# Three tables instead of five gathered for the last step of a recommendation tower, and gather ids in two transfers

## The chip, the core and the metric

The kernel runs on one core of a Trainium2 chip. The metric is the time of one execution on the device, in microseconds (us); lower is better. The core has five engines that run their own instruction streams and meet at semaphores: PE (matrix products, with weight loads shown apart as PEld), DVE (vector), ACT (scalar), POOL (which here issues the gathers) and SP (which issues the other transfers). Sixteen DMA engines move the data.

## The reference

For each of 2048 samples, 26 rows are looked up in 26 tables of width 128. With the bottom vector of the sample that makes 27 vectors; the products of all pairs of them (351), followed by the bottom vector, go through a small network with one output.

```python
e = jnp.stack([tbl_0[ids[:, 0]], tbl_1[ids[:, 1]], ..., tbl_25[ids[:, 25]]], axis=1)
all_emb = jnp.concatenate([bottom_output[:, None, :], embeddings], axis=1)
gram = jnp.einsum('bfd,bgd->bfg', all_emb, all_emb)
z = gram[:, _TRIU_I, _TRIU_J]
h = jnp.concatenate([z, r_bottom_output], axis=1)
h = jnp.maximum(h @ W_top1 + b_top1, 0.0)
h = jnp.maximum(h @ W_top2 + b_top2, 0.0)
y = h @ W_top3
```

Tables 0, 20, 21 and 25 have 1000 rows, 1 to 5 and eight others 1250, eight of the rest 12500 and one 125000. All numbers are fp32.

## The kernel before

The batch is cut into 8 steps of 256 samples, each of two tiles ("slots") of 128 samples. A step must bring 27 vectors per sample into embT, with the width of 128 on the partitions. There are two ways for a table.

Seventeen tables (GATHERED) are gathered: for each slot and table POOL issues one indirect DMA that brings 128 rows into emb (L269). They come in five groups per slot, four of four tables and one of one. PE transposes a group into a PSUM bank of a ring of three (transpose_group, L331) and ACT copies it to embT (copy_out, L439). In the text T(slot, j) is such a group. POOL may gather into a group's place again when PE has transposed it in the step before (the wait at L267).

Nine tables (OH: 1, 2, 3, 4, 5, 0, 20, 21, 25, numbered m=0 to 8) are kept whole in SBUF, in two parts, table_hi and table_lo, whose sum is the table. DVE makes a one-hot matrix of the step's ids (make_onehot, L523) and PE multiplies the table with it (read_table, L297): 20 products for a table of 1250 rows, 16 for one of 1000. In the text A(m) is such a read. SP loads these tables and their ids. In step 0, ACT rounds each table as it lands to table_hi (L461), and DVE subtracts (split_lo, L536) to get table_lo.

In the last step some of these nine, the "late" ones (late_tables, L58), are gathered instead: LAST_LATE = 5, so m=4 to 8. POOL issues their gathers ahead of time, one table (two slots) at the end of each of the steps 1 to 5 (gather_late, L254 and L276 to L281), into the staging buffer of the tables, which is free by then. PE transposes the rows in the last step instead of reading the table (transpose_late, L301).

The order on PE in a step is written out (L391 to L418): A(0), pairs of the last tile of the step before, A(1), its first layer, A(2), then T(0,0), A(3), T(0,1), A(4), T(0,2), A(5), T(0,3), A(6), T(0,4), A(7), A(8), T(1,0), T(1,1), the pair products of slot 0 (gram, L342: 256 small matmuls, in the text gram 0), T(1,2), second layer of the tile before (L387), transposed pairs (L350), T(1,3), first layer of slot 0 (L354, L358), T(1,4), gram of slot 1 (gram 1), second layer of slot 0. After gram, DVE transposes the result (L545) and ACT packs it (L444, L447).

SP issues in order: all ids of the gathers (L209), row_ids, a small constant that DVE needs for the one-hots, then per table m its one-hot ids and its rows in two parts (load_table); from m=4 on it waits until a staging buffer is free. The bottom vectors of step 0 come behind table 2, the weights behind the last table. POOL waits for s_ids, then starts its gathers.

Of the kernel before, what the change touches and what calls it, by code (L numbers as in the profile page):

```python
# [10 lines left out]
TILES = BATCH // P  # L11
PAIR = 2
# [9 lines left out]
STAGES = 4  # L22
GATHERED = [f for f in range(N_TABLES) if f not in ONE_HOT]

FIRST_LATE, LAST_LATE = 0, 5
LAST_GATHERED = max(FIRST_LATE, LAST_LATE)
SLOTS = [-1] + GATHERED + OH
N_ROWS = 1 + len(GATHERED)
# [70 lines left out]
def dlrm_tower(nc, bottom, ids, oh_ids, tables, oh_tables, row_ids, w1_pairs, w1_bottom, b1, w2, b2, w3, y):  # L99
# [4 lines left out]
    with ctx:  # L104
        def sb(name, shape, dt=fp32):
            return ctx.enter_context(nc.sbuf_tensor(name, shape, dt))
# [4 lines left out]
        def sem(name):  # L111
            return ctx.enter_context(nc.semaphore(name))

        NG = len(GATHERED)
        ids_sb = sb("ids_sb", [P, TILES, NG + LAST_GATHERED], mybir.dt.uint32)
# [18 lines left out]
        row_ids_sb = sb("row_ids_sb", [ROWS_PER_BLOCK, len(BLOCK_KINDS), MAX_BLOCKS])  # L134
# [9 lines left out]
        gram_ps = ps("gram_ps", [P, QUAD, QUAD])  # L144
        mlp_ps = [ps(f"mlp_ps{i}", [P, 512]) for i in range(2)]

        s_ids = sem("ids_loaded")
        s_bot = [sem(f"bottom_loaded_{s}") for s in range(PAIR)]
        s_bot_in = sem("bottom_in_embT")
        s_const = sem("row_ids_loaded")  # L150
# [25 lines left out]
        def made(step, m):  # L176

            if step == 0 or m > 1:
                return (NOH + 1) * step + m + 2
            return (NOH + 1) * step + (3 if m == 0 else 1)
# [3 lines left out]
        @block.sync  # L187
        def _(sp):
            def load_bottom(step, slot):
                t = step * PAIR + slot  # L190
                sp.dma_start(botT[:, slot, :], bottom[:, t * P:(t + 1) * P]).then_inc(s_bot[slot], 16)

            def load_oh_ids(step, m):
                sp.dma_start(oh_ids_sb[:, m, :], oh_ids[step:step + 1, m, :].to_broadcast([P, MB])).then_inc(s_oh_ids[m], 16)

            def reload_oh_ids(step, m):
                if step < STEPS and m not in late_tables(step):
                    if m not in late_tables(step - 1):
                        sp.wait_ge(s_oh, made(step - 1, m))
                    load_oh_ids(step, m)  # L200

            def load_table(m):

                n = OH_BLOCKS[m]
                rows = oh_tables[m].rearrange("(p n) d -> p n d", n=n)
                for part in (slice(0, WIDE), slice(WIDE, ROWS_PER_BLOCK)):
                    sp.dma_start(staged[m % STAGES][part, 0:n, :], rows[part]).then_inc(s_tab[m % STAGES], 16)

            sp.dma_start(ids_sb[:, :, :], ids).then_inc(s_ids, 16)  # L209
            sp.dma_start(row_ids_sb[:, :, :], row_ids).then_inc(s_const, 16)  # L210
            for m in range(NOH):
                if m not in late_tables(0):
                    load_oh_ids(0, m)
                if m >= STAGES:
                    sp.wait_ge(s_hi, m - STAGES + 1)
                    sp.wait_ge(s_oh, made(0, m - STAGES))
                load_table(m)
                if m == 2:
                    for slot in range(PAIR):
                        load_bottom(0, slot)  # L220
            sp.dma_start(w1z_sb[:, :, :], w1_pairs.rearrange("(k p) n -> p k n", p=KP)).then_inc(s_w, 16)
            sp.dma_start(w1b_sb[:, :], w1_bottom).then_inc(s_w, 16)
            sp.dma_start(w2_sb[:, :, :], w2.rearrange("(k p) n -> p k n", p=P)).then_inc(s_w, 16)
            sp.dma_start(w3_sb[:, :], w3.to_broadcast([P, H2])).then_inc(s_w, 16)
            sp.dma_start(b1_sb[:, :], b1).then_inc(s_w, 16)
            sp.dma_start(b2_sb[:, :], b2.to_broadcast([P, H2])).then_inc(s_w, 16)

            for m in (1, 0):
                reload_oh_ids(1, m)
            for step in range(STEPS):  # L230
                if step > 0:

                    sp.wait_ge(s_bot_in, (step - 1) * PAIR + 2)
                    sp.wait_ge(s_m1, NT1 * ((step - 1) * PAIR + 2))
                    load_bottom(step, 1)
                for m in range(2, NOH):
                    reload_oh_ids(step + 1, m)
                for m in (1, 0):
                    reload_oh_ids(step + 2, m)
                if step + 1 < STEPS:  # L240
                    sp.wait_ge(s_bot_in, step * PAIR + 1)
                    sp.wait_ge(s_m1, NT1 * (step * PAIR + 1))
                    load_bottom(step + 1, 0)
            sp.wait_ge(s_rows, 1)
            sp.dma_start(y.rearrange("(t p) o -> t (p o)", p=P), y_rows[:, :]).then_inc(s_out, 16)
            sp.wait_ge(s_out, 16)

        @block.gpsimd
        def _(pool):
            pool.memset(ident[:, :], 0.0).then_inc(s_id0, 1)  # L250
            pool.wait_ge(s_id0, 1)
            pool.affine_select(out=ident[:, :], in_=ident[:, :], compare_op=ALU.not_equal, fill=1.0,
                               base=0, pattern=[[-1, P]], channel_multiplier=1).then_inc(s_ident, 1)
            def gather_late(step, m):  # L254
                for slot in range(PAIR):
                    row = len(GATHERED) + m - (NOH - LAST_GATHERED)
                    pool.indirect_dma_start(
                        out=late_emb[:, m - (NOH - LAST_GATHERED), slot, :], out_offset=None, in_=tables[row],
                        in_offset=bass.IndirectOffsetOnAxis(ap=ids_sb[:, step * PAIR + slot, row:row + 1], axis=0),
                    ).then_inc(s_late[m], 16)  # L260

            pool.wait_ge(s_ids, 16)
            for step in range(STEPS):
                for slot in range(PAIR):
                    for j in range(GROUPS):
                        if step > 0:
                            pool.wait_ge(s_fill, filled(step - 1, ("T", slot, j)))  # L267
                        for row, _ in group_features(j):
                            pool.indirect_dma_start(  # L269
                                out=emb[:, slot, row, :], out_offset=None, in_=tables[row],  # L270
                                in_offset=bass.IndirectOffsetOnAxis(ap=ids_sb[:, step * PAIR + slot, row:row + 1], axis=0),
                            ).then_inc(s_emb[slot][j], 16)
                    if step == 0 and slot == 0:
                        for m in late_tables(0):
                            gather_late(0, m)
                late = late_tables(STEPS - 1)  # L276
                if 0 < step <= len(late):
                    if step == 1:

                        pool.wait_ge(s_oh, made(0, NOH - 1))  # L280
                    gather_late(STEPS - 1, late[step - 1])  # L281
# [348 lines left out]
```

## Time and profile before

| | us |
|---|---|
| median of 3 runs (384.08 to 385.0) | 384.29 |
| the profiled execution | 384.77 |
| its span, first to last instruction | 383.0 |
| PE busy (matmuls) | 339.7 |
| POOL busy | 274.2 |
| DVE busy | 216.8 |
| ACT busy | 148.7 |

The profile is of one execution. The times of instructions are counted from the start of its span. For an instruction, the idle time of its engine just before it is given with what ended it: another engine's instruction, a DMA, or "issue", in which the engine waited for nothing that the profile shows. PE's granted clock is given as a share of full speed: 1.00 is 2.4 GHz, 0.50 is 1.2 GHz. POOL's busy time leaves out the gaps between two gathers, which the profile books as "issue".

### The profile page before, as it was taken

The page shows a single profiled execution, that of the slowest core. Times are in us where ns is not written, and L with a number is a line of the kernel's source. Part 1 is how long each engine was busy: PE and PEld are TensorE (multiplying, and loading weights), DVE is VectorE, ACT ScalarE, POOL GpSimd, SP SyncE. Part 2 cuts the span into 40 slices and gives each one's busy share as a digit, 9 for nine tenths or more (in the row PEclk, how much of TensorE's full clock was granted, in tenths as well). Part 3 has the DMA queues.
Part 4 walks back from the last instruction along what each step waited for, and adds up shares of the span by engine and source line. Part 5 has one row for each costly group of instructions (what it writes and reads, how often), then busy time and mean ns, then how long its engine had stood idle before and what let it go on. Part 6 is the DMA issues. An engine that isn't in the chain of part 4 may idle for free.

```text
span 383.0 us, 14085 instructions
## 1 busy us (share of the span) xinstructions
PE 339.7 (89%) x6295; PEld 315.4 (82%) x6295; DVE 216.8 (57%) x145; ACT 148.7 (39%) x291; POOL 274.2 (72%) x288
## 2 busy tenths in 40 slices
PE   0677768999999999999999999999999998995796
PEld 0667657998889978998889988999789987893695
DVE  4799652587446944778436953769425864330211
ACT  1456431344414443444423433344423534136232
POOL 5788777777777777777777777777777777777600
PEclk9999999999999999999999999999999999999889
DMA  6999932244223433244222432234232222222200
GB/s 163 253 249 250 296 78 72 64 106 99 66 69 83 106 87 69 55 108 102 65 74 84 96 95 70 56 102 104 69 75 62 76 52 51 62 59 51 55 0 3
DMA packets 24150, 35.72 MB, mean 93 GB/s; under 512 B 6484, under 2 KB 18020, under 8 KB 24136
## 3 DMA queue, kind: packets, MB, share of 16 engines
q0 software_dynamic: 9024, 18.50, 19.8%
q1 hardware_dynamic: 15112, 17.05, 17.5%
q8 instruction: 7, 0.11, 0.1%
q14 instruction: 7, 0.06, 0.0%
HBM read 35.52 MB, written 0.01 MB: 93 GB/s over the span
## 4 chain that ended last, share of the span: by engine, by line
PE 56%; POOL 23%; issue 9%; DVE 4%; DMA 4%; ACT 3%; POOLq 0%; DVEq 0%
PE ring L297 23%; POOL emb L269 22%; PE gram_ps L342 10%; PE mlp_ps L358 10%; PE ring L331 4%; PE mlp_ps L387 3%; PE mlp_ps L354 3%; DMA emb<-tbl,ids_sb 3%; DVE onehot L523 2%; PE ring L350 1%; DVE gramT L545 1%; ACT embT L439 1%; ACT pairs L447 1%; DMA ids_sb<-ids 1%; ACT gramT L444 1%
## 5 line engine op out<-in xcount | busy, mean ns | idle before, releaser
L269 POOL DMA_INDIRECT emb<-tbl,ids_sb x272 | 264.1, 971 | 84.5 <-issue 78.0
L523 DVE TENSOR_TENSOR onehot<-oh_ids_sb,row_ids_ps 125x2560 fp32r<-125x2560 int32 (+1 forms) x67 | 173.2, 2595 | 42.5 <-PE ring L297 34.4
L297 PE MATMUL ring<-onehot,table_hi 125*128 125x256 f32 x614 | 158.8, 297 | 21.0 <-DVE table_lo L536 19.0
L297 PE MATMUL ring<-onehot,table_lo 125*128 125x256 f32 x614 | 152.0, 285 | 0.0
L439 ACT COPY embT<-ring 128x256 f32<-128x256 f32 (+2 forms) x152 | 93.1, 675 | 140.2 <-PE ring L297 104.6
L297 PEld LDWEIGHTS ring<-onehot,table_hi 125*128 125x128 f32 x614 | 119.1, 194 | 25.3 <-issue 16.7
L297 PEld LDWEIGHTS ring<-onehot,table_lo 125*128 125x128 f32 x614 | 119.3, 194 | 0.2
L545 DVE STREAM_TRANSPOSE gramT<-gram_ps 128x864 f32<-128x864 f32 x16 | 17.3, 1083 | 102.3 <-PE gram_ps L342 102.3
L342 PE MATMUL gram_ps<-embT 128*27 128x27 f32 x4096 | 53.3, 195 | 8.2 <-issue 2.9
L342 PEld LDWEIGHTS gram_ps<-embT 128*27 128x27 f32 x4096 | 44.6, 105 | 18.1 <-issue 15.9
L358 PE MATMUL mlp_ps<-pairsT,w1z_sb 117*128 117x128 f32 x384 | 51.6, 278 | 0.1
L331 PE MATMUL ring<-ident,emb 128*128 128x128 f32 x272 | 43.7, 280 | 6.8 <-DMA emb<-tbl,ids_sb 6.6
L358 PEld LDWEIGHTS mlp_ps<-pairsT,w1z_sb 117*128 117x128 f32 x384 | 47.6, 195 | 0.3 <-ACT pairsT L439 0.3
L331 PEld LDWEIGHTS ring<-ident,emb 128*128 128x128 f32 x272 | 31.7, 143 | 9.0 <-issue 6.9
L452 ACT ACTIVATE h_sb<-mlp_ps,b_sb 128x128 f32<-128x128 f32 x64 | 23.5, 367 | 29.9 <-PE mlp_ps L358 29.9
L387 PE MATMUL mlp_ps<-w_sb,h_sb 128*128 128x256 f32 x128 | 31.1, 386 | 0.0
L387 PEld LDWEIGHTS mlp_ps<-w_sb,h_sb 128*128 128x128 f32 x128 | 23.1, 190 | 2.8
L354 PE MATMUL mlp_ps<-botT,w1b_sb 128*128 128x128 f32 x128 | 23.4, 286 | 0.0
L444 ACT COPY gramT<-gramT 128x169 f32<-128x169 f32 x16 | 5.5, 345 | 39.9 <-DVE gramT L545 39.2
L354 PEld LDWEIGHTS mlp_ps<-botT,w1b_sb 128*128 128x128 f32 x128 | 18.5, 195 | 0.0
L550 DVE TENSOR_TENSOR h_sb<-mlp_ps,b_sb 128x256 f32<-128x256 f32 x16 | 6.8, 425 | 15.4 <-PE mlp_ps L387 15.4
L461 ACT CAST table_hi<-staged 125x1280 fp32r<-125x1280 f32 (+1 forms) x9 | 10.7, 1187 | 11.2 <-DMA staged<-tbl 11.2
(26 smaller groups left out, 76.2 us busy)
## 6 DMA issues: line engine op xcount, KB each, us to landing
oh_ids_sb<-oh_ids SPq DMA_DIRECT2D x67, 128.0 KB, 3.2
emb<-tbl,ids_sb POOLq DMA_INDIRECT x272, 2.5
staged<-tbl SPq DMA_DIRECT2D x5, 560.0 KB
staged<-tbl SPq DMA_DIRECT2D x4, 448.0 KB
botT<-bottom SPq DMA_DIRECT2D x16, 64.0 KB
w1z_sb<-w_pairs SPq DMA_DIRECT2D x1, 702.0 KB
w_sb<-w SPq DMA_DIRECT2D x1, 512.0 KB
staged<-tbl SPq DMA_DIRECT2D x5, 65.0 KB
```

Of the source, the lines that this page charges most:

```text
L269: pool.indirect_dma_start(out=emb[:, slot, row, :], out_offset=None, in_=tables[row], in_offset=bass.IndirectOffsetOnAxis(ap=ids_sb[:, ste ...
L297: last = pe.matmul(out, part[:, OH_AT[m] + b, :], onehot[m % 2][:, b, :], start=(b == 0 and part is table_hi), stop=(b == n - 1 and part i ...
L331: last = pe.transpose(ring[bank_of(entry)][:, i, :], emb[:, slot, row, :], ident[:, :])
L342: last = pe.matmul(gram_ps[s * QUAD:s * QUAD + N_FEAT, q, 0:N_FEAT], e, e, start=True, stop=True)
L354: pe.matmul(mlp_ps[n % 2][:, 0:P], w1b_sb[:, n * P:(n + 1) * P], botT[:, slot, :], start=True, stop=False)
L358: last = pe.matmul(mlp_ps[n % 2][:, 0:P], w1z_sb[:, k, n * P:(n + 1) * P], pairsT[:, k, :], start=False, stop=(k == KT - 1))
L387: last = pe.matmul(mlp_ps[0][:, 0:H2], h1_sb[:, k, :], w2_sb[:, k, :], start=(k == 0), stop=(k == NT1 - 1))
L439: nc.scalar.copy(out, src).then_inc(s_free, 1)
L452: nc.scalar.activation(h1_sb[:, n, :], mlp_ps[n % 2][:, 0:P], ACT.Relu, bias=b1_sb[:, n:n + 1]).then_inc(s_h1, 1)
L461: nc.scalar.copy(table_hi[:, OH_AT[m]:OH_AT[m] + n, :], staged[m % STAGES][0:ROWS_PER_BLOCK, 0:n, :]).then_inc(s_hi, 1)
L523: made_it = nc.vector.tensor_tensor(out=onehot[m % 2][:, 0:n, :], in0=oh_ids_sb[0:ROWS_PER_BLOCK, m, :].unsqueeze(1).to_broadcast([ROWS_PE ...
L545: nc.vector.transpose(gramT[:, 0:N_FEAT, 0:QUAD], gram_ps[:, :, 0:N_FEAT].rearrange("p q g -> p g q")).then_inc(s_gT, 1)
```

## The change

LAST_LATE goes from 5 to 3. The late tables are then m=6, 7 and 8, gathered at the end of steps 1, 2 and 3; m=4 (table 5, 1250 rows) and m=5 (table 0, 1000 rows) are read by PE in the last step too, with one-hots by DVE and ids by SP. The ids of the gathers have 20 columns instead of 22 and come in two transfers: the two tiles of step 0 first, the other 14 tiles behind table 2, with a semaphore of their own for which POOL waits ahead of step 1. row_ids are issued behind the first table's one-hot ids instead of ahead of them.

```diff
-FIRST_LATE, LAST_LATE = 0, 5
+FIRST_LATE, LAST_LATE = 0, 3
...
-        s_ids = sem("ids_loaded")
+        s_ids = sem("first_ids_loaded")
+        s_more_ids = sem("more_ids_loaded")
...
-            sp.dma_start(ids_sb[:, :, :], ids).then_inc(s_ids, 16)
-            sp.dma_start(row_ids_sb[:, :, :], row_ids).then_inc(s_const, 16)
+            sp.dma_start(ids_sb[:, 0:PAIR, :], ids[:, 0:PAIR, :]).then_inc(s_ids, 16)
             for m in range(NOH):
                 if m not in late_tables(0):
                     load_oh_ids(0, m)
                 if m >= STAGES:
                     sp.wait_ge(s_hi, m - STAGES + 1)
                     sp.wait_ge(s_oh, made(0, m - STAGES))
+                if m == 0:
+                    sp.dma_start(row_ids_sb[:, :, :], row_ids).then_inc(s_const, 16)
                 load_table(m)
                 if m == 2:
+                    sp.dma_start(ids_sb[:, PAIR:TILES, :], ids[:, PAIR:TILES, :]).then_inc(s_more_ids, 16)
                     for slot in range(PAIR):
                         load_bottom(0, slot)
...
             pool.wait_ge(s_ids, 16)
             for step in range(STEPS):
+                if step == 1:
+                    pool.wait_ge(s_more_ids, 16)
```

## Rows read from the trace of the kernel before

**Rows 1.** The page: gathers on POOL (count, busy us, mean ns, idle); GB/s by fortieths.

```profile
GB/s 163 253 249 250 296 78 72 64 106 99 66 69 83 106 87 69 55 108 102 65 74 84 96 95 70 56 102 104 69 75 62 76 52 51 62 59 51 55 0 3
...
L269 POOL DMA_INDIRECT emb<-tbl,ids_sb x272 | 264.1, 971 | 84.5 <-issue 78.0
```

**Rows 2.** The chain of waits that ended last: start, us, what.

```profile
0.74 2.37 DMA ids_sb<-ids
...
360.38 2.48 DMA emb<-tbl,ids_sb
```

**Rows 3.** The timeline of POOL: start, us, instruction, idle before and its releaser.

```profile
42.05 1.78 POOL L269 DMA_INDIRECT emb<-tbl,ids_sb  x1 [0.30 <-issue]
44.14 0.94 POOL L269 DMA_INDIRECT emb<-tbl,ids_sb  x1 [0.30 <-issue]
...
361.63 0.95 POOL L269 DMA_INDIRECT emb<-tbl,ids_sb  x1 [0.30 <-issue]
```

**Rows 4.** The timeline of PE: T(1,1) in step 0; places in steps 4 to 7.

```profile
46.29 0.65 PE L331 MATMUL ring<-ident,emb 128*128 128x128 f32 x4 [0.53 <-DMA emb<-tbl,ids_sb]
...
197.07 0.47 PE L297 MATMUL ring<-onehot,table_hi 125*128 125x256 f32 x1
...
231.41 0.60 PE L331 MATMUL ring<-ident,emb 128*128 128x128 f32 x4
...
240.77 0.47 PE L297 MATMUL ring<-onehot,table_hi 125*128 125x256 f32 x1
...
299.71 0.60 PE L331 MATMUL ring<-ident,emb 128*128 128x128 f32 x4
...
304.94 0.60 PE L331 MATMUL ring<-ident,emb 128*128 128x128 f32 x4
...
330.52 0.47 PE L297 MATMUL ring<-onehot,table_hi 125*128 125x256 f32 x1
```

**Rows 5.** The timeline of PE in the last step: T(0,1), T(0,3), T(1,0), T(1,1), T(1,3).

```profile
344.67 0.60 PE L331 MATMUL ring<-ident,emb 128*128 128x128 f32 x4
...
346.59 0.66 PE L331 MATMUL ring<-ident,emb 128*128 128x128 f32 x4
...
348.96 0.62 PE L331 MATMUL ring<-ident,emb 128*128 128x128 f32 x4
352.96 1.11 PE L331 MATMUL ring<-ident,emb 128*128 128x128 f32 x4 [3.39 <-DMA emb<-tbl,ids_sb]
...
362.98 1.11 PE L331 MATMUL ring<-ident,emb 128*128 128x128 f32 x4 [1.99 <-DMA emb<-tbl,ids_sb]
```

**Rows 6.** Stretches of five grams: length, PE and PEld busy, clock, DMA share, GB/s.

```profile
224.60:228.34 3.74, 3.36 (x256) 2.80 (x256) 1.00 0.32 89
235.68:239.13 3.45, 3.15 (x256) 2.69 (x256) 1.00 0.45 106
279.85:283.90 4.05, 3.60 (x256) 2.94 (x256) 1.00 0.37 92
...
354.00:357.91 3.91, 3.67 (x256) 3.26 (x256) 0.73 0.20 50
368.86:371.13 2.27, 2.27 (x256) 2.23 (x256) 1.00 0.00 0
```

**Rows 7.** Waits of PE over the whole span: us in total, times, longest.

```profile
PE gram_ps L342 <- issue: 2.9, 2, 1.7
PE ring L297 <- DVE onehot L523: 1.4, 6, 0.5
```

**Rows 8.** Timelines of SP, DVE and ACT in step 0, columns as in rows 3.

```profile
1.20 0.36 SPq L210 DMA_DIRECT2D row_ids_sb<-row_ids  x1
...
3.27 0.18 DVE L561 COPY row_ids_ps<-row_ids_sb 125x20 f32<-125x20 f32 x1 [0.58 <-DMA row_ids_sb<-row_ids]
...
9.44 1.26 ACT L461 CAST table_hi<-staged 125x1280 fp32r<-125x1280 f32 x1 [7.42 <-DMA staged<-tbl]
...
41.80 1.22 DVE L536 TENSOR_TENSOR table_lo<-staged,table_hi 125x1024 fp32r<-125x1024 f32 x1
```

## The prediction

> **What bounds the kernel now.** I read the costliest groups first. The gathers on POOL are the longest entry: 272 instructions, and the idle time ahead of them is put down to issue, not to another engine [rows 1]. Next the timeline of POOL: from 44 us on the gathers follow each other without a break, (361.63 - 44.14) / 254 = 1.25 us apart, from the gather at 44.14, the 28th, to the last, the 282nd (272 for the steps, 10 for the late tables) [rows 3]. So POOL is a fixed queue of 1.25 us pieces, and any wait for data moves with the number of pieces ahead of it.
>
> Then the timeline of PE, step by step. A step without late gathers needs 34 x 1.25 = 42.5 us of POOL, one with a pair of late gathers 45.0. PE's own step is 240.77 - 197.07 = 43.70 us in step 4 [rows 4]. POOL therefore falls behind by 1.3 us in each of steps 1 to 5, from a lead that step 0 left. The lead is gone in step 5: steps 5 and 6 together take 330.52 - 240.77 = 89.75 us where two of step 4 are 87.40 [rows 4], and step 6 has a short wait for gathered rows. In the last step PE has less to read and is ahead: it waits 3.39 us for group T(1,1) and 1.99 us for T(1,3) [rows 5]. The chain of waits agrees: it runs through POOL to the gather that starts at 360.38 and lands 2.48 us later, at 362.86; T(1,3) starts at 362.98 [rows 2, 5]. So the end is set by POOL's 281st gather and by what PE does after it. Last the grams (256 small matmuls each) with their granted clock: 3.45 us in step 4, 4.05 in step 5, 2.27 for the last one, which runs after all gathers have ended; the first gram of the last step has 0.73 of the clock, behind the 3.39 us of idling [rows 6].
>
> **Four gathers less.** LAST_LATE 5 to 3 takes tables m=4 and m=5 from the gathers, two slots each: 4 x 1.25 = 5.0 us less on POOL. The remaining pairs run at the ends of steps 1, 2 and 3; steps 4 and 5 have none. T(1,3)'s last gather moves from 360.38 to 355.4 and lands at 357.9; T(1,1) lands at 347.9; the last gather of all has landed at 359.1 (356.6 + 2.5).
>
> **Steps 5 and 6.** With POOL 2.5 us earlier in step 5 and 5.0 us in step 6 nothing is late there, and I take step 4's 43.70 for both: 89.75 - 87.40 = 2.35 us won. About 1 us of it is waiting, the rest the slower grams (4.05 against 3.45 [rows 6]): same work, same clock, but after the wait PE stands elsewhere against the rhythm of the gathers, and I read the difference so. If the grams stay slow, 1.2 us of it is not won. PE enters step 7 at 328.17.
>
> **Two tables read in the last step.** T(0,1) comes 14.15 us after the start of a step (344.67 - 330.52 [rows 4, 5]), now at 342.32. Before, T(0,1) to T(0,3) took 346.59 - 344.67 = 1.92 us with two late tables transposed in between; with the same two tables read it took 304.94 - 299.71 = 5.23 us in step 6 [rows 4, 5]. That is +3.31 us on PE, and T(0,3) is at 347.55. From there to T(1,0) 348.96 - 346.59 = 2.37 us [rows 5], and 1.1 us for the two groups of four transposes (one takes up to 0.60 [rows 4]): gram 0 starts at 351.0, where it now starts at 354.00. T(1,1)'s data landed 2.5 us before PE comes to it, so the 3.39 us wait is gone. These 3.31 us are covered by that wait; without it they would be on the path in full. DVE has two more one-hots to make and SP two more id transfers of 128 KB for them, in step 6. They stand where they stand in every other step, and PE's waits for one-hots sum to 1.4 us in six places of the whole run [rows 7]; I cost them at nothing, at most 0.5 us (the longest of those). SP's bottom transfer is queued behind the two added waits, but waits longer for PE's products itself.
>
> **After gram 0.** In step 4 gram 0 to T(1,3) took 231.41 - 224.60 = 6.81 us, T(1,3) to gram 1 235.68 - 231.41 = 4.27 us [rows 4, 6]. T(1,3) is ready for PE at 357.8 and landed at 357.9, a tie; gram 1 starts at 362.2. Before, T(1,3) to gram 1 took 368.86 - 362.98 = 5.88 us: T(1,3) itself 1.11 against 0.60 us, at a clock that fell while PE idled [rows 4 to 6]. PE no longer idles there, so 1.6 us of cold work go too. Gram 1 runs after the last landing, so 2.27 us, to 364.45. It ended at 371.13. What follows does not change: the span ends 383.0 - 371.13 = 11.87 us later, at **376.3**, 6.7 us less. Counted from POOL it is 5.0 + 1.6 = 6.6, the same.
>
> **The ids in two transfers.** The first part is 20 KB, the rest 143 KB behind table 2. The transfer of 176 KB landed 2.37 us after issue [rows 2]; that of row_ids, 10 KB, some 2.07 us after (1.20 to 3.27 [rows 8]). So POOL starts about 0.3 us earlier; between 0 and 2.37 us, and I take 0.3. It does not reach the end: gathers that run beside DVE's subtractions for table_lo are stretched until these end (42.05 lasts 1.78 us beside 41.80 to 43.02 [rows 3, 8]), so DVE, not the first gather, sets where POOL stands when step 0 is over. The Trainium skill, "DMA: Bandwidth & Descriptors", Rules for kernel authors, speaks against the split: small transfers should be coalesced, as under 64 KB one pays mostly overhead. By it the first part would gain nothing and the second pay once more; the two landings above agree so far that an eighteenth of the bytes saves only 0.3 us.
>
> What can matter more is table 0. ACT rounds it when it lands, at 9.44 [rows 8], and DVE and PE run from there through step 0. As many issues stand ahead of it as before (row_ids and the one-hot ids change places), but 156 KB less: at the 250 GB/s of these slices [rows 1] up to 0.6 us earlier, or nothing if its issue decides. The 143 KB come back later in the full stretch, 0.6 us, and one more issue of 0.4, in front of table 3 and the bottom inputs: 0 to 1.0 us, as PE then waits for them or not. And PE waits 0.53 us in step 0 for T(1,1), whose data come through the same loaded queues [rows 4]. Range for step 0: 1.0 us less to 1.0 us more; I take nothing, since T(1,1) holds what table 0 may give. The wait that POOL has before step 1 is over long before (45 us). A shift in step 0 also moves PE against the gathers; two grams of a step could grow from 3.74 + 3.45 to 8.1 us [rows 6], but each growth moves PE on by as much, so in sum no more than one gather's 1.25 us; at best 0.4 us less.
>
> **Rivals.** (a) Step 0 gains too: table 0 and T(1,1) come earlier, PE and POOL by up to 1.0 us: 376.6. For it: fewer bytes ahead. Against: 0.53 us of waiting for T(1,1). (b) Only POOL's share comes, 5.0 us, because grams stay slow or the clock falls again in the last step: 379.3. (c) The change does not do what it says: gathers become fewer, but POOL stands still for as long elsewhere (stretched gathers in step 0, emb buffers not yet free). Then T(1,3) lands at 362.9 as now and only the cold work goes, 1.6 us: 382.7. Against: nowhere does POOL wait for PE by more than its usual gap [rows 1]. (d) Slower: the loop of PE changes by two pairs of branches, and PE stops for its instructions. It did so in two places of step 0, 2.9 us in sum [rows 7], and in no later step. If that came back in each of the seven others, 7 x 2.9 = 20.3 us, less the 6.7: 397.9. It decides from 1 us a step on. The Trainium skill, "Runtime: NRT & Kernel Launch", Instruction fetch mechanics, states that a taken branch to a page that is not held forces a fetch; by it every step could stall. The trace shows no such stall after step 0, so the loop is held now, and the change makes it shorter.
>
> **How the numbers follow.** The profiled execution took 384.77 us, 1.77 beyond its span; the median of the runs shown is 384.29, 0.48 less. The forecast is 376.3 + 1.77 = 378.1 on its scale, less 0.48: **377.6 us**. Chances: forecast 0.60, (a) 0.18, (b) 0.13, (c) 0.05, (d) 0.04. The range, 375.8 to 380.0, reaches from (a) with 0.8 us to spare for the unknown of step 0 to (b) with 0.7. A measurement of this kernel can tell about 0.3%, 1.2 us. (c) at 382.7 lies near that bound; half of it, 0.03, I give to no change, 0.93 to faster, 0.04 to slower.
>
> **What would show it.** Right: 278 gathers 1.25 us apart, the last starting near 356.6; steps 5 and 6 as long as step 4; in the last step no wait for gathered rows over 0.5 us, full clock from T(1,1) to gram 1, and gram 1 near 362. Wrong: a wait of 1 us or more before T(1,1) or T(1,3); grams of 4 us in steps 1 to 4; PE waiting for one-hots of m=4 or m=5 in the last step; table 3 rounded later than DVE wants it; table 0 rounded far from 9.4 us.

## The result, and the profile after

The changed kernel takes 381.38 us (median of 12, 379.96 to 383.61) where the kernel before, beside it, takes 384.01 (12, 381.37 to 385.0): 0.995 of the time, 95% interval 0.9929 to 0.9972. That is faster by 0.5%; 377.6 was forecast, so 3.8 us are missing, and the time lies above the range. The profiled execution took 381.9 us with a span of 380.1.

The page of after: the chain of waits by engine, and the gathers, which answer [rows 1]. In the kernel before, POOL had 23% of that chain and PE 56%.

```profile
PE 75%; POOL 8%; DVE 6%; issue 5%; ACT 4%; DMA 2%; DVEq 0%; POOLq 0%
...
L274 POOL DMA_INDIRECT emb<-tbl,ids_sb x272 | 263.2, 968 | 84.0 <-issue 76.8
```

The timeline of POOL (start, us, instruction, idle before and its releaser): first and last gather, which answer [rows 3].

```profile
2.90 1.10 POOL L274 DMA_INDIRECT emb<-tbl,ids_sb  x1 [1.43 <-DMA ids_sb<-ids]
...
355.27 0.94 POOL L274 DMA_INDIRECT emb<-tbl,ids_sb  x1 [0.30 <-PE ring L311]
```

The timeline of ACT: table 0 is rounded, as in [rows 8].

```profile
7.57 1.26 ACT L466 CAST table_hi<-staged 125x1280 fp32r<-125x1280 f32 x1 [5.55 <-DMA staged<-tbl]
```

POOL does what was forecast and a little more: the last gather starts at 355.27 where 356.6 was worked out. Table 0 comes 1.87 us earlier than in [rows 8]. Now the timeline of PE, which answers [rows 4, 5]: step 0 from T(1,1) to its end, the beginnings of steps 1, 5, 6 and 7, and in the last step gram 0, T(1,3) and gram 1.

```profile
45.70 0.65 PE L336 MATMUL ring<-ident,emb 128*128 128x128 f32 x4 [1.25 <-DMA emb<-tbl,ids_sb]
46.29 1.50 PE L347 MATMUL gram_ps<-embT 128*27 128x27 f32 x97
48.64 1.82 PE L347 MATMUL gram_ps<-embT 128*27 128x27 f32 x128 [0.85 <-issue]
52.92 0.42 PE L347 MATMUL gram_ps<-embT 128*27 128x27 f32 x31 [2.47 <-issue]
53.27 1.12 PE L336 MATMUL ring<-ident,emb 128*128 128x128 f32 x4
56.11 0.98 PE L355 MATMUL ring<-ident,pairs 128*117 128x128 f32 x3 [1.72 <-ACT pairs L452]
...
62.69 2.53 PE L347 MATMUL gram_ps<-embT 128*27 128x27 f32 x166
66.58 1.30 PE L347 MATMUL gram_ps<-embT 128*27 128x27 f32 x90 [1.36 <-issue]
67.81 3.22 PE L392 MATMUL mlp_ps<-w_sb,h_sb 128*128 128x256 f32 x8
70.69 0.47 PE L302 MATMUL ring<-onehot,table_hi 125*128 125x256 f32 x1
...
245.77 0.47 PE L302 MATMUL ring<-onehot,table_hi 125*128 125x256 f32 x1
...
289.74 0.47 PE L302 MATMUL ring<-onehot,table_hi 125*128 125x256 f32 x1
...
333.98 0.47 PE L302 MATMUL ring<-onehot,table_hi 125*128 125x256 f32 x1
...
356.67 2.33 PE L347 MATMUL gram_ps<-embT 128*27 128x27 f32 x256
...
361.73 0.60 PE L336 MATMUL ring<-ident,emb 128*128 128x128 f32 x4
...
365.99 2.34 PE L347 MATMUL gram_ps<-embT 128*27 128x27 f32 x256
```

And the waits of PE, as in [rows 7]:

```profile
PE gram_ps L347 <- issue: 4.7, 3, 2.5
...
PE ring L336 <- DMA emb<-tbl,ids_sb: 1.3, 1, 1.3
```

The only wait for gathered rows in the whole span is now in step 0 (45.70); the two of the last step are gone. But step 1 begins at 70.69. In the profile of before it began at 65.67 (the first read of a table in step 1 in PE's timeline):

```profile
46.87 3.30 PE L342 MATMUL gram_ps<-embT 128*27 128x27 f32 x218
51.43 0.51 PE L342 MATMUL gram_ps<-embT 128*27 128x27 f32 x38 [1.27 <-issue]
51.88 0.66 PE L331 MATMUL ring<-ident,emb 128*128 128x128 f32 x4
...
59.04 2.35 PE L342 MATMUL gram_ps<-embT 128*27 128x27 f32 x159
63.06 1.04 PE L342 MATMUL gram_ps<-embT 128*27 128x27 f32 x97 [1.67 <-issue]
64.03 1.99 PE L387 MATMUL mlp_ps<-w_sb,h_sb 128*128 128x256 f32 x8
65.67 0.47 PE L297 MATMUL ring<-onehot,table_hi 125*128 125x256 f32 x1
```

Steps 1 to 4 then take 245.77 - 70.69 = 175.08 us, against 240.77 - 65.67 = 175.10 before. So the kernel loses 5.0 us in step 0 and carries it unchanged through step 4. Where in step 0, the stretches of before and of after show (columns: length; busy us and count of PE, PEld, DVE, ACT, POOL; granted clock; DMA share; GB/s). Before:

```profile
48.00:52.00 4.00, 2.42 (x155) 1.98 (x156) 1.27 (x2) 0.00 (x0) 3.09 (x4) 1.00 0.44 89
52.00:56.00 4.00, 2.28 (x20) 2.05 (x20) 3.79 (x2) 2.54 (x5) 3.08 (x4) 1.00 0.28 74
56.00:60.00 4.00, 3.98 (x115) 3.71 (x115) 0.00 (x0) 1.77 (x6) 3.09 (x4) 1.00 0.32 83
```

After:

```profile
48.00:52.00 4.00, 1.69 (x128) 1.40 (x128) 2.34 (x1) 0.00 (x0) 3.09 (x4) 1.00 0.46 132
52.00:56.00 4.00, 1.46 (x35) 1.02 (x34) 2.32 (x2) 1.41 (x3) 3.09 (x4) 0.66 0.35 86
56.00:60.00 4.00, 3.89 (x18) 3.90 (x19) 1.47 (x1) 1.19 (x2) 3.08 (x4) 0.50 0.39 76
...
68.00:72.00 4.00, 4.00 (x18) 3.46 (x19) 1.94 (x4) 0.84 (x2) 3.08 (x4) 0.71 0.18 49
```

In the profiled step 0 of before the clock is 1.00 throughout. After, PE is busy for 1.69 of the 4 us ahead of 52 (it stops for instructions and waits), and then the clock falls to 0.50, the lower of its two levels (1.2 GHz), for most of 52 to 60 and again from 67 on. The rows split the 5.0 us. Gram 0 takes 6.98 us (46.29 to 53.27) where it took 5.01; its stops sum to 3.32 us, not 1.27. From there to gram 1 it is 9.42 us for 7.16, mostly at the low clock, with the same wait of 1.72 us in it. Gram 1 takes 5.12 for 4.99, and the eight products of the second layer 2.88 (67.81 to 70.69) for 1.64. Gram 0 had started 0.58 earlier. So in these two profiles some 2 us are stops for instructions and 3.5 us are work at the low clock. The span adds up: 376.3 forecast, +5.0 in step 0, +0.8 in steps 5 and 6 (88.21 for 87.40), -2.0 in the last step, gives 380.1. Those 2.0 us in the last step are the loss coming back in part: PE arrives later, POOL has issued its last gather (355.27 to 356.21), and gram 0 runs in 2.26 us (to 358.93), not 3.74.

### The profile page after: what moved, and what is told of

Same layout as the page of the kernel before. It is cut to its first block, busy times and chain, and to the rows that moved or that the text cites. A ratio compares the mean times of both kernels' runs of the same rounds, so it can differ in the third digit from the quotient of the medians.

```text
span 380.1 us, 14123 instructions
## 1 busy us (share of the span) xinstructions
PE 342.4 (90%) x6327; PEld 319.5 (84%) x6327; DVE 222.1 (58%) x147; ACT 148.8 (39%) x291; POOL 269.6 (71%) x284
## 4 chain that ended last, share of the span: by engine, by line
PE 75%; POOL 8%; DVE 6%; issue 5%; ACT 4%; DMA 2%; DVEq 0%; POOLq 0%
PE ring L302 32%; PE gram_ps L347 14%; PE mlp_ps L363 12%; POOL emb L274 8%; PE ring L336 5%; PE mlp_ps L392 5%; PE mlp_ps L359 4%; DVE onehot L528 4%; PE ring L355 2%; ACT embT L444 2%; DVE gramT L550 2%; DMA emb<-tbl,ids_sb 2%; ACT pairs L452 1%; ACT gramT L449 1%; DMA ids_sb<-ids 0%
## 5 line engine op out<-in xcount | busy, mean ns | idle before, releaser
L528 DVE TENSOR_TENSOR onehot<-oh_ids_sb,row_ids_ps 125x2560 fp32r<-125x2560 int32 (+1 forms) x69 | 178.4, 2594 | 45.0 <-PE ring L302 37.6
L302 PE MATMUL ring<-onehot,table_hi 125*128 125x256 f32 x632 | 163.1, 296 | 19.9 <-DVE table_lo L541 17.9
L302 PE MATMUL ring<-onehot,table_lo 125*128 125x256 f32 x632 | 156.1, 285 | 0.0
L302 PEld LDWEIGHTS ring<-onehot,table_hi 125*128 125x128 f32 x632 | 122.2, 193 | 24.3 <-issue 16.8
L302 PEld LDWEIGHTS ring<-onehot,table_lo 125*128 125x128 f32 x632 | 122.6, 194 | 0.2
L347 PE MATMUL gram_ps<-embT 128*27 128x27 f32 x4096 | 52.5, 194 | 9.8 <-issue 4.7
L392 PE MATMUL mlp_ps<-w_sb,h_sb 128*128 128x256 f32 x128 | 32.3, 397 | 0.0
L392 PEld LDWEIGHTS mlp_ps<-w_sb,h_sb 128*128 128x128 f32 x128 | 23.9, 197 | 3.4 <-issue 0.3
```

Of the source, the lines that this page charges most:

```text
L302: last = pe.matmul(out, part[:, OH_AT[m] + b, :], onehot[m % 2][:, b, :], start=(b == 0 and part is table_hi), stop=(b == n - 1 and part i ...
L347: last = pe.matmul(gram_ps[s * QUAD:s * QUAD + N_FEAT, q, 0:N_FEAT], e, e, start=True, stop=True)
L392: last = pe.matmul(mlp_ps[0][:, 0:H2], h1_sb[:, k, :], w2_sb[:, k, :], start=(k == 0), stop=(k == NT1 - 1))
L528: made_it = nc.vector.tensor_tensor(out=onehot[m % 2][:, 0:n, :], in0=oh_ids_sb[0:ROWS_PER_BLOCK, m, :].unsqueeze(1).to_broadcast([ROWS_PE ...
```

## Experiments

Theory F, formed first: the second transfer of ids and the earlier table 0 crowd the queues in step 0. Theory P: PE's program after is shorter by two branches ahead of the loop's first gram, so its stops for instructions fall at worse places (after 97 and 225 of the 256 products of gram 0, where before has one, after 218). Theory L: the buffers moved by 128 bytes. Theory C: the clock lost in step 0 is what counts, and with three late tables PE, not POOL, sets the end, so it now shows in the time. The last one came from the runs. In the recorded texts of the first four runs theory P is called rival C, and in the first of them L stands for what the late tables are worth.

**The two parts apart, and the traffic.** Three late tables with the ids in one transfer, that is the kernel before with one line as after:

```diff
-FIRST_LATE, LAST_LATE = 0, 5
+FIRST_LATE, LAST_LATE = 0, 3
```

> Only the first half of the change: three late tables, but all gather ids in one transfer and row_ids in its old place. After the change, step 0 ended 5.0 us later than before (first read of step 1 at 70.7 instead of 65.7) although its first read began 1.9 us earlier. Theory F (front): that loss comes from the two transfers, which put more traffic and PE's instruction stops together at gram 0; then here step 1 begins near 65.7, steps 5 and 6 save some 2 us, the last step 4.4, and the time is 376.5 to 379. Rival L (late tables): the three late tables are worth only some 2.6 us themselves; then 381 to 382 with step 1 still at 65.7. Rival C (code): the program of PE, shorter by two branches, moves the places at which PE stops for instructions; then step 1 begins near 70 or later here too, and the time is 381 to 383.

381.95 us, ratio 0.9977 (0.995 to 1.0005); step 1 begins at 70.21. So the loss in step 0 is there without the second transfer.

Five late tables with two transfers (after, with one line as before):

```diff
-FIRST_LATE, LAST_LATE = 0, 3
+FIRST_LATE, LAST_LATE = 0, 5
```

> Only the second half: the ids in two transfers, row_ids moved, but five late tables as before. Theory F: first read at 10.6, step 1 begins near 70; PE then comes so late that it no longer waits for gathers in steps 5 to 7, and the time is 380.5 to 383, with most of the loss hidden by the waits that PE had. Rival C: the program of PE is that of before, so it stops as before (2.9 us, clock at 1.00 in step 0), step 1 begins at 64 to 65.7, the end is set by POOL, which is 1.2 us earlier: 382.5 to 383.5.

382.83 us, ratio 0.9997 (0.998 to 1.0014). By itself the split of the ids moves the time by nothing that can be measured. Step 1 begins at 67.09, 1.4 us later than in the profile of before, and the span is 1.0 us shorter: PE's waits for gathered rows in the last step shrank in sum instead (timeline of PE; compare 3.39 and 1.99 us in [rows 5]):

```profile
351.79 0.65 PE L336 MATMUL ring<-ident,emb 128*128 128x128 f32 x4 [1.82 <-DMA emb<-tbl,ids_sb]
...
361.97 0.65 PE L336 MATMUL ring<-ident,emb 128*128 128x128 f32 x4 [2.22 <-DMA emb<-tbl,ids_sb]
```

After, with the rest of the ids behind all tables, ahead of the weights:

```diff
 if m == 2:
-    sp.dma_start(ids_sb[:, PAIR:TILES, :], ids[:, PAIR:TILES, :]).then_inc(s_more_ids, 16)
     for slot in range(PAIR):
         load_bottom(0, slot)
+sp.dma_start(ids_sb[:, PAIR:TILES, :], ids[:, PAIR:TILES, :]).then_inc(s_more_ids, 16)
 sp.dma_start(w1z_sb[:, :, :], w1_pairs.rearrange("(k p) n -> p k n", p=KP)).then_inc(s_w, 16)
```

> After the change, with the second transfer of ids (143 KB) moved from behind table 2 to behind the last table. Theory F in its narrow form (these 143 KB in front of table 3 delay tables 3 to 8): tables 3 and 8 are rounded 0.5 us earlier or more, the last subtraction of table_lo near 39.9 instead of 40.4, step 1 begins 0.5 to 5 us earlier than 70.7, time 376 to 381. Theory F in its wide form (all traffic that is still in flight at gram 0 counts, not its place): the loss stays, 380 to 382. Rival C: no change, 381 to 382.

382.01 us, ratio 0.9955 (0.9929 to 0.9982); step 1 at 71.74. No gain from a freer queue there.

After, with one third of the first layer's weights and one quarter of the second layer's loaded and used in place of the rest; the number of products stays, the output is not the reference's:

```diff
-sp.dma_start(w1z_sb[:, :, :], w1_pairs.rearrange("(k p) n -> p k n", p=KP)).then_inc(s_w, 16)
+sp.dma_start(w1z_sb[:, 0, :], w1_pairs[0:KP, :]).then_inc(s_w, 16)
...
-sp.dma_start(w2_sb[:, :, :], w2.rearrange("(k p) n -> p k n", p=P)).then_inc(s_w, 16)
+sp.dma_start(w2_sb[:, 0, :], w2[0:P, :]).then_inc(s_w, 16)
...
```

> After the change, but of the first layer's weights only one of three parts and of the second layer's one of four is loaded and used for all, 852 KB less behind the tables; the same products are made with these parts, so the weights of the network are not the reference's. Theory F: the queues are empty some 3 us earlier, PE's stops for instructions in step 0 sum to 2.9 us or less instead of 4.7, its clock stays at 1.00, step 1 begins at 63.5 to 65.5, time 374.5 to 377.5. Rival C (places of the stops in the program, whatever the traffic): stops of 4 us or more as after the change, step 1 near 70, time 380 to 382.

380.14 us, ratio 0.9926 (0.9898 to 0.9954); step 1 at 68.32, the span 378.0. The queues have far less to carry at 44 to 48 us (103 GB/s, a DMA share of 0.50; 315 and 1.02 in after), but the stops (4.2 us) and the low clock (0.50 from 50 to 60 us) stay. The time is 1.2 us below after and 1.8 below the run with one transfer, which was timed on the same chip, and step 1 comes 2.4 us earlier in its profile. So crowded queues can be 1 to 2 us of the loss; theory F does not explain the rest.

**The place of PE's program.** After, with nine transposes of the identity ahead of the loop, 18 instructions:

```diff
 pe.wait_ge(s_ident, 1)
+for _ in range(9):
+    pe.transpose(mlp_ps[1][:, 0:P], ident[:, :], ident[:, :])
```

> After the change, with nine transposes of the identity ahead of PE's loop: 18 instructions in idle time, as many as the two removed branches had ahead of gram 0, so that gram 0 stands again where it stood before in PE's instruction stream. Theory P (places): before, PE's next instructions were fetched from 44 us on, 2.9 us ahead of gram 0; after the change only as gram 0 began, and it took 7.0 us instead of 5.0, after which the clock fell. Then here the fetch starts 2 us or more ahead of gram 0, gram 0 takes 5.0 to 5.4, step 1 begins at 65 to 68 instead of 70.7, and the time is 376.5 to 379.5. Rival T (traffic or chance, not places): gram 0 of step 0 takes 6.3 to 7.4 as in the four looks at this program, step 1 begins at 68 to 72, time 380 to 382.5.

The same shift with the ids in one transfer:

> Three late tables, all gather ids in one transfer, and the nine transposes ahead of PE's loop. Theory P: as with two transfers, gram 0 of step 0 takes 5.0 to 5.4 instead of 7.2, step 1 begins at 65 to 69 instead of 70.2, and the time falls from 382.0 to 377.5 to 380. If the two transfers matter on their own, this is 0.5 to 2 us slower than the kernel with two transfers and the same shift; if not, within 0.5. Rival T: 381 to 383.

And the kernel before with 60 small products ahead of the loop (240 instructions in the built program), which puts its stop in gram 0 where the kernel after has the second of its two, after 226 products (225 there); the earlier one, after 97, does not come:

```diff
+for _ in range(60):
+    pe.matmul(mlp_ps[1][0:QUAD, 0:QUAD], ident[:, 0:QUAD], ident[:, 0:QUAD], start=True, stop=True)
```

> The kernel before, with 60 small products of the identity ahead of PE's loop (240 instructions, in idle time): gram 0 stands 16 instructions earlier within its piece of 256, near where the change put it. Theory P: gram 0 of step 0 takes 6.3 to 7.4 us instead of 5.0 and step 1 begins 3 to 6 us later than 65.7. Theory A (absorbed): in this kernel the loss does not reach the end, since POOL's gathers set it: waits for gathered rows in the last step shrink from 5.4 us to under 3, the last gather still starts at 360 to 362, and the time stays at 382 to 384.5. Rival to A: the loss adds to the end, 386 to 389. Rival T to P: gram 0 stays at 5.0.

The kernel before once more, for what step 0 does from one execution to the next:

> The kernel before, unchanged, for a second look at step 0. Theory P: gram 0 of step 0 takes 4.9 to 5.4 us again, the fetch ahead of it starts 2 us or more before it. Theory A: if the clock falls in step 0 this time, step 1 begins 1 to 4 us later than 65.7 and the time is still 381.5 to 385. Rival T: gram 0 of 6 us or more turns up here too.

The shifted ones take 381.04 us (0.9929, 0.9903 to 0.9955) and 381.67 (0.9959, 0.9934 to 0.9984); step 1 begins at 70.44 and 70.79. The first stop in gram 0 does go, and the one that stays is 2.51 us in the first and 2.79 in the second, for 2.47 in after and 1.59 with one transfer unshifted. It comes after 216 products, nine earlier, as 18 instructions ahead make nine products of a matmul and a weight load each: the stop keeps its place in the count of PE's instructions, not in time. The timeline of PE in the first of the two:

```profile
45.88 3.47 PE L347 MATMUL gram_ps<-embT 128*27 128x27 f32 x216
51.86 0.69 PE L347 MATMUL gram_ps<-embT 128*27 128x27 f32 x40 [2.51 <-issue]
```

The moved kernel before takes 383.18 us (0.9998, 0.9975 to 1.0022): step 1 comes at 67.79, 2.1 us later, and the time does not move. (Its clock was down ahead of 40 us too, 0.91 from 12 to 40.) Before once more (384.7 us): step 1 at 66.73, with the clock down from 62 to 66. So theory P explains where the stops lie, not the 5 us; and the profile of before that the forecast used has the better step 0 of two, by 1.1 us.

**The addresses.** With 20 columns of ids in place of 22, every later buffer lies 128 bytes lower, so the gathered 512-byte rows start at other places modulo 512. After with the old addresses (32 words more, as shown), and before with the new ones modulo 512 (96 words more):

```diff
 ids_sb = sb("ids_sb", [P, TILES, NG + LAST_GATHERED], mybir.dt.uint32)
+ids_pad = sb("ids_pad", [P, 32])
```

> The kernel after, with an unused buffer of 128 bytes a partition behind the ids, so that every later buffer lies at the address that it has in the kernel before (ids for three late tables are 1280 bytes a partition, for five 1408). Theory L, the addresses: 512-byte rows that land off their old boundary make the transfers of the first 45 us slower (239 GB/s at 12 to 40 us in the kernel after, 252 before), so the queues run on beside the first products. It expects 248 to 256 GB/s here, the queues at most 250 GB/s at 46 to 48 us (307 after), step 1 to begin at 66 to 68.5 (70.7 after) and a time of 377 to 379.5. Rival N, the addresses do nothing: 237 to 245 GB/s, step 1 at 70 to 71.7, 380.8 to 382.

> The kernel before, with an unused buffer of 384 bytes a partition behind the ids, so that every later buffer lies off a 512-byte boundary by as much as in the kernel after. Theory L expects the loss of the first step here too: 237 to 245 GB/s at 12 to 40 us, step 1 at 69 to 71.5 in place of 65.7 to 66.7, and hardly a longer time (383 to 385), since GpSimd's gathers set the end with five late tables and their waits in the last step shrink from 5.0 to 1 us or less. Rival N expects the kernel before: 250 to 253 GB/s, step 1 at 65.5 to 67, waits of 4.5 to 5.5 us, 383.5 to 384.7.

380.86 us (0.992, 0.9894 to 0.9946) and 382.94 (0.9998, 0.998 to 1.0017). The stretch from 12 to 40 us (columns as above) in after and in after with the old addresses, with what the latter has left at 46 to 50:

```profile
12.00:40.00 28.00, 21.87 (x160) 20.53 (x159) 27.09 (x15) 15.20 (x20) 22.50 (x19) 1.00 1.06 239
```

```profile
12.00:40.00 28.00, 22.55 (x161) 21.21 (x160) 27.26 (x15) 15.66 (x21) 22.51 (x19) 1.00 1.05 263
46.00:50.00 4.00, 2.33 (x161) 2.11 (x148) 1.36 (x1) 0.11 (x1) 2.92 (x4) 0.70 0.38 88
```

The rate follows the addresses: 263 GB/s with the old ones, and 238 in the kernel before with the new ones, where it had 252. But the old addresses don't take the loss away: with 263 GB/s gram 0 starts at 45.26, the clock falls within 3 us, and step 1 begins at 71.69. Theory L is right on the rate and fails on the loss of the kernel after. In the kernel before it did come about as expected: the moved one has a stop of 3.25 us in gram 0 and step 1 at 69.80. It waits only 0.8 us for gathered rows in its last step and takes the time of before, so 4.1 us of a later step 1 are hidden there. Old addresses and old place of the program together, with three late tables, were not run.

**The clock by itself.** Every timed execution has its time and its mean granted clock. Grouped by the clock (the kernel before beside each set, and all runs but the one with fewer weights; three executions, at 383.22, 384.06 and 386.63 us, are left out, and with them the first slope is 0.57):

```
mean clock      three late tables      five late tables
                n    median us         n    median us
0.970-0.979     8    382.75            13   383.85
0.980-0.983     22   382.36            47   383.64
0.984-0.988     33   381.57            57   382.99
0.989-0.992     24   380.60            27   382.75
0.993-1.000     13   379.53             2   382.94
line through all: with (1 - clock) x 380 us as the full clock that was lost,
three late: 378.7 + 0.53 per us lost (95%: 0.41 to 0.65)
five late:  382.3 + 0.15 per us lost (95%: 0.07 to 0.23)
```

The mean clock is alike in both kernels (0.985), since with five late tables up to 3.6 us of it are lost in the last step, beside the waits for gathers, where it costs little; with three, all of it is lost in step 0. The one execution with a mean clock of 1.000, of the kernel after with the fill described next, took 376.82 us, and without all filled kernels the first slope is 0.51 (0.32 to 0.71). The line is no proof of a cause. The test is to hold the clock: seven products of the identity in step 0 alone, into a bank free there, ahead of PE's wait for the packed pairs (the 1.72 us at 56.11).

```diff
 transpose_group(step, 1, 2)
...
+with pe.If(step == 0):
+    for _ in range(7):
+        pe.matmul(mlp_ps[1][:, 0:P], ident[:, :], ident[:, :], start=True, stop=True)
```

They take part in PE's program too, so the stop in gram 1 comes 14 products earlier (152, not 166). First in the kernel after, and in the one with the old addresses (the first of its set):

> The kernel after with the seven products of the identity in step 0 alone, the buffers where the kernel after has them. Theory C expects step 1 at 68 to 69.7 (70.7 after) and 378.4 to 380.4. Its rival expects 70.2 to 71.2 and 380.8 to 382. Beside the three other kernels of this set it tells whether the addresses and the fill each bring something of their own: if both theories hold, this one lies between the kernel after and the third of the set.

> The first kernel of this set, and in step 0 seven more products of the identity into a bank that is free there, between the reads of slot 1's third group and the wait for the packed pairs, where the tensor engine stands idle for 4 us. Theory C, the clock falls in step 0 because the engine stands idle around that wait: with the fill it falls for less than the 7 to 8 us that it lasts in the kernel after, step 1 begins 1 to 3 us earlier than in the first kernel of this set, and the time is shorter by as much. Rival: the clock falls as long as before, since the idle time that counts is that behind the stops for instructions inside the product of slot 0 or behind step 0's second product; then nothing is gained (within 0.5 us).

380.35 us (0.9913, 0.9885 to 0.9941), step 1 at 67.33; and 381.35 (0.9931, 0.9898 to 0.9965), step 1 at 69.69. The second of them gains nothing in the median over the same kernel without the fill (380.86), though step 1 comes 2.0 us earlier in its profile; with 6 and 7 executions that spread over 4 us neither a gain of 2 us nor none is shown. So the four were set side by side on one chip: after, after with the fill, that with the 18 instructions as well, and before with the fill.

> The kernel after once more, beside the three others on one chip. All theories expect 380.8 to 382 and a mean granted clock of 0.983 to 0.987 over its executions.

> The kernel after with seven more products of the identity in step 0, ahead of the wait for the packed pairs. Theory C (with three late tables the tensor engine sets the end, so 1 us of full clock lost in step 0 costs 0.6 us): the fill lifts the mean clock by 0.005 to 0.007, so 1.9 to 2.7 us of full clock, and the time falls by 1.1 to 1.6 us against the kernel after of this set, to 379.4 to 380.6. Rival S (the stops for instructions and not the clock make the loss): within 0.5 us of the kernel after.

> The kernel before this one in the set, with nine transposes of the identity ahead of the loop, so that the tensor engine's program lies 18 instructions later, where the kernel before has it. Theory C alone expects the time of the unshifted one, within 0.4 us. If the place of the program adds a loss of its own, this one is faster by another 0.5 to 1 us, 378.6 to 379.8, since the shift alone had taken away the first stop of step 0's first product and 0.3 us of the time.

> The kernel before with the seven products of the identity in step 0. Theory C with GpSimd as the bound of the five-table kernel: the mean clock rises here too (by 0.003 to 0.007), step 1 begins at 65 to 67, and the time stays within 0.5 us of the kernel before (slope 0.13: 0.2 to 0.3 us). Its rival, that a loss in step 0 costs the same in both kernels, expects 1 to 1.6 us less than the kernel before, 381.5 to 382.

They take 382.25 us (0.9978, 0.9956 to 1.0001), 381.04 (0.9932, 0.9902 to 0.9962), 379.85 (0.9933, 0.9912 to 0.9955) and 382.99 (1.0007, 0.999 to 1.0025). The mean clocks over the executions are 0.983, 0.993, 0.993 and 0.989. Two stretches of after once more:

```profile
52.00:56.00 4.00, 2.28 (x38) 1.82 (x27) 3.58 (x2) 1.42 (x3) 2.94 (x4) 0.50 0.22 53
56.00:60.00 4.00, 4.00 (x21) 4.00 (x20) 0.21 (x1) 1.55 (x3) 3.09 (x4) 0.50 0.31 82
```

The same two in the shifted and filled one:

```profile
52.00:56.00 4.00, 3.72 (x56) 3.44 (x41) 3.48 (x2) 2.19 (x5) 3.09 (x4) 1.00 0.37 82
56.00:60.00 4.00, 4.00 (x90) 3.84 (x91) 0.31 (x1) 2.27 (x6) 3.09 (x4) 1.00 0.33 86
```

PE is now busy through the wait and the clock stays up until 62. The clock gained, (0.993 - 0.983) x 380 = 3.8 us, should bring 0.53 x 3.8 = 2.0 us; the medians fall by 1.2 and 2.4, the means by 1.9 and 2.3. Mixing the executions of after and filled at random gives as large a difference of the means in fewer than 1 of 100 cases. In the kernel before the fill also holds the clock (1.00 from 44 to 72 us) and brings nothing: its last step still waits for POOL.

```profile
352.07 1.10 PE L331 MATMUL ring<-ident,emb 128*128 128x128 f32 x4 [3.07 <-DMA emb<-tbl,ids_sb]
...
362.10 0.91 PE L331 MATMUL ring<-ident,emb 128*128 128x128 f32 x4 [1.96 <-DMA emb<-tbl,ids_sb]
```

The shifted and filled kernel has the lowest median of all, 379.85, below both kernels beside it on that chip. What the shift adds to the fill is not told apart (the two ratios are 0.9932 and 0.9933, the means 380.5 and 380.2).

All profiled programs in one table, from the stretch 40 to 76 us (full clock lost is (1 - clock) x 36 us) and PE's timeline:

| profiled program | clock lost in step 0, us | step 1 begins, us | span, us |
|---|---|---|---|
| before; before with the fill | 0; 0 | 65.67; 66.31 | 383.0; 382.1 |
| before once more | 1.8 | 66.73 | 382.9 |
| five late, two transfers; before moved by 240; before, other addresses | 3.2 each | 67.09; 67.79; 69.80 | 382.0; 381.2; 380.6 |
| after filled; after filled and shifted | 1.8; 1.8 | 67.33; 67.43 | 378.6; 378.0 |
| after filled, on the last chip | 3.2 | 68.47 | 379.5 |
| after; three late, one transfer; that one shifted | 5.0 each | 70.69; 70.21; 70.79 | 380.1; 380.2; 380.3 |
| fewer weights; old addresses filled | 5.0; 5.0 | 68.32; 69.69 | 378.0; 380.8 |
| after once more; rest of ids late; after shifted | 6.8 each | 71.42; 71.74; 70.44 | 382.0; 380.6; 380.3 |
| after, old addresses | 8.6 | 71.69 | 381.3 |

A line through the 18 gives 66.0 + 0.75 per us of clock lost for the begin of step 1 (correlation 0.92). With the sum of PE's stops in the grams of step 0 the correlation is 0.77, so stops remain a partner of the clock here. In the upper three rows a later step 1 doesn't lengthen the span; in the lower ones it does.

## Why the prediction was wrong, point by point

- **The failed step** is the one on step 0: "Range for step 0: 1.0 us less to 1.0 us more; I take nothing", together with its base. The sum took PE's entry into step 5 (240.77) from one profiled execution, whose step 0 had lost no clock, as if it belonged to the kernel. Step 0 took 5.0 us more here: 2 us of stops for instructions and 3.5 us of work at the low clock, less 0.6 of an earlier start, in the profiles of before and after. The base is a small part of it, as far as two profiles show: before once more began step 1 at 66.73. The eight profiles with three late tables and no fill begin it at 68.32 to 71.74. It differs by up to 4 us among the kernels with five late tables too, where the gathers on POOL hide it. The change took the cover away. The forecast had read that POOL sets the end; it did not ask what PE's own chain would be once POOL did not, beyond the last step. At no clock lost the line puts the executions with three late tables at 378.7 us, 1.1 above the forecast.
- **Four gathers less**: right. The gathers stay 1.25 us apart, and the last starts at 355.27, 6.4 us earlier than in [rows 3]: 5.0, and 1.2 that POOL already has at its 28th gather (42.95, 44.14 in [rows 3]). The text had left that to DVE. DVE's last subtraction does start 1.36 us earlier (40.44, 41.80 in [rows 8]), but the gather beside it (40.45) takes 0.95 us and is not stretched as the one at 42.05 was.
- **Steps 5 and 6**: 88.21 for 87.40, so 1.5 of the 2.35 us came. The two grams of step 6 still take 4.0 us each, which the text had priced as a case.
- **Two tables read in the last step**: right. Gram 0 starts 22.69 us into the step (22.83 worked out), no wait for gathered rows is left, and no one-hot of m=4 or m=5 is late: PE's waits for one-hots stay at 1.4 us.
- **After gram 0**: the clock is 1.00 there as expected; gram 1 starts at 365.99, 3.8 us later than worked out (5.0 from step 0 and 0.8 from steps 5 and 6, less 2.0 won in this step), 9.32 us after gram 0 where 11.2 were worked out.
- **The ids in two transfers**: the landing gained 0.48 us (0.3 taken), table 0 1.87 us (at most 0.6 taken; the text had named a table 0 far from 9.4 as a sign of being wrong). It reaches gram 0 with 0.58 us, since T(1,1) then waits 1.25 us and not 0.53 [rows 4], which is the cover that the text named. The kernel with this part alone keeps its time.
- **The rivals**: (c) did not happen, although the time lies near its 382.7, which is chance: POOL was faster, PE was late. (d) came in step 0 only: the stops grew from 2.9 to 4.7 us there, and no later step has one, so the loop is held. The Trainium skill, "Runtime: NRT & Kernel Launch", Instruction fetch mechanics, calls the crossing into a new block of instructions "mostly hidden"; in these traces it is not in step 0, at 0.3 to 3.3 us a stop inside the grams, and the measurement decides. The low clock that follows was no rival at all, though [rows 6] showed a clock that falls behind an idle PE.

What stays open: why step 0 loses more clock with three late tables (5.0 to 8.6 us in each profile of that kernel and its relatives without the fill) than with five (0 to 3.2). Traffic, addresses and the place of the program were each changed alone, and none brought it to the level of five. The fill did in three of four profiles (1.8, 1.8 and 3.2 us; 5.0 with the old addresses), but it doesn't tell what made PE idle more. Stops and clock were not parted by a run of their own. The nearest to it is the kernel with the old addresses, without and with the fill: its stops in the grams are alike (5.8 and 6.2 us in sum), the clock lost is 8.6 and 5.0, and step 1 begins 2.0 us earlier in the profile, a gain that its times don't show.

## What to carry to other kernels

Before a bound is taken away, ask what it has been hiding: lay out the chain of the engine that is next, from its first instruction, and take the parts of it that run only once (a first step with loads, instruction fetches and a clock that may fall) from several executions, since under the old bound their spread leaves no trace in the time. Read the mean clock of every timed execution beside its time: where the two move together, the matmul engine sets the end, and a few dummy products in an idle stretch are a cheap test of it. The Trainium skill, "TensorE: Matmul & The Clock Gate", HAM oscillation — how this bites in real kernels, speaks of the same loss, a tensor engine that waits for data and then runs at the lower clock; the runs here agree, with 1.2 us of the median won by seven products, and 2.4 together with the shift.

## What the hardware showed that was not expected

- One us of lost clock goes with 0.53 us of time where PE bounds the kernel and with 0.15 where POOL does; of the fill's 3.8 us of clock, 1.2 to 2.4 reached the time in the first and nothing in the second.
- With the buffers of gathered 512-byte rows and tables moved by 128 bytes, 237 to 249 GB/s flow at 12 to 40 us in ten profiled programs, 244 to 267 in seven with the old addresses, the DMA engines loaded in full in both (the one with fewer weights, moved too, is left out: 253). No difference in the time could be measured.
- A gram of 256 small matmuls takes 2.26 us once the gathers are over and 3.4 to 4.0 beside them in steps 1 to 6 of after, so a step that is late against the gathers wins part of its delay back.
